# Two buffers and one counter per engine for the row-norm maxima of an attention layer

**Profiler page.** How to read it: one execution, slowest core, us unless ns; L and a number is a source line. 1 busy time by engine, 2 the same in 40 slices (tenths; PEclk the granted TensorE clock), 3 DMA queues, 4 the chain that set the end, 5 groups by cost and what they waited for, 6 DMA issues and landing times. The chain is left out here.

```text
span 2284.7 us, 22568 instructions; the slowest of 8 cores (2258.8 to 2284.7 us)
## 1 busy us (share of the span) xinstructions
PE 1601.7 (70%) x7146; PEld 618.0 (27%) x7240; DVE 638.0 (28%) x1497; ACT 799.1 (35%) x935; POOL 159.1 (7%) x199
## 2 busy tenths in 40 slices
PE   3835888639888279883576755852489998999931
PEld 2411333103332033330111111310134443444300
DVE  1323333233332332323212122356011112111153
ACT  0013666526666267663476800031011101110130
POOL 1010000100001000000000021000112201220000
PEclk9966999859999589995687955875699999999975
DMA  8680323702328013240000002600977603771003
GB/s 102 100 112 1 56 38 56 102 0 38 56 38 120 0 20 56 38 74 1 1 1 1 1 6 41 133 12 6 134 73 73 66 1 37 74 74 19 1 1 147
DMA packets 173473, 109.02 MB, mean 48 GB/s; under 512 B 102478, under 2 KB 163920, under 8 KB 172336
## 3 DMA queue, kind: packets, MB, share of 16 engines
q0 software_dynamic: 167584, 90.65, 31.0%
q1 hardware_dynamic: 5776, 16.91, 2.5%
HBM read 189.07 MB, written 8.65 MB: 87 GB/s over the span
## 5 line engine op out<-in xcount | busy, mean ns | idle before, releaser
L344 ACT ACTIVATE pt<-sp,cbias 128x1024 bf16<-128x1024 f32 (+3 forms) x640 | 622.8, 985 | 299.8 <-PE sp L332 287.8
L372 PE MATMUL op<-pt,vbuf 128*65 128x512 bf16 (+3 forms) x1280 | 368.2, 372 | 135.0 <-DVE pt L353 63.1
L327 PE MATMUL sp<-qbuf,kbuf 64*128 64x512 bf16 (+3 forms) x640 | 236.8, 379 | 2.1 <-DVE cbias L309 2.1
L332 PE MATMUL sp<-qbuf,kbuf 64*128 64x512 bf16 (+3 forms) x640 | 237.1, 379 | 0.0
L719 PE MATMUL gps<-x1b,wgb 128*128 128x512 bf16 x752 | 186.1, 389 | 67.2 <-DMA wub<-wuT 59.9
L736 ACT ACTIVATE sgb<-gps 128x512 bf16<-128x512 f32 x96 | 57.3, 597 | 422.3 <-PE gps L719 422.3
L372 PEld LDWEIGHTS op<-pt,vbuf 128*65 128x65 bf16 x1280 | 119.8, 115 | 263.6 <-issue 220.4
L281 PE MATMUL pp<-qsq,ones_col_bf 128*1 128x512 bf16 x96 | 55.7, 580 | 188.4 <-ACT qsq L279 188.4
L728 PE MATMUL ups<-x1b,wub 128*128 128x512 bf16 x753 | 181.6, 382 | 0.8
L216 PE MATMUL pp<-xstg,wkb 128*128 128x512 bf16 x481 | 144.7, 415 | 48.1 <-DMA xstg<-xfm 42.8
L755 PE MATMUL dps<-hbuf,wdb 128*128 128x512 bf16 x752 | 165.2, 379 | 3.1 <-DVE hbuf L740 2.2
(11 more groups left out here) (89 smaller groups left out, 1185.6 us busy)
## 6 DMA issues: line engine op xcount, KB each, us to landing
xstg<-xfm POOLq DMA_DIRECT2D x32, 1024.0 KB, 9.3
xstg<-xq POOLq DMA_DIRECT2D x16, 1024.0 KB, 8.9
wgb<-wgT POOLq DMA_DIRECT2D x48, 256.0 KB, 4.3
wub<-wuT POOLq DMA_DIRECT2D x48, 256.0 KB, 5.3
xres<-xq SPq DMA_DIRECT2D x32, 256.0 KB, 4.4
yout<-y SPq DMA_DIRECT2D x1, 8192.0 KB, 22.8
wdb<-wdT POOLq DMA_DIRECT2D x1, 6144.0 KB, 44.5
wqb<-wqT POOLq DMA_DIRECT2D x4, 512.0 KB, 13.2
```

The costliest lines, as they stand in the source:

```text
L327: nc.tensor.matmul(sp[buf][:, js * 128: 512], kbuf[pb][0:64, hp * T + kb * 128: hp * T + kb * 128 + 128], qbuf[pb][0:64, hp * TOWN + qbase ...
L332: s_s.inc(nc.tensor.matmul(sp[buf][:, 512 + js * 128: 1024], kbuf[pb][64:128, hp * T + kb * 128: hp * T + kb * 128 + 128], qbuf[pb][64:128 ...
L344: s_exp.inc(nc.scalar.activation(pview, sview, AF.Exp, bias=cbias[pb][:, 0:1]))
L372: lastpv = nc.tensor.matmul(ops[hl][:, js * 128: 512], vbuf[pb][:, kb * VGW + (2 * hp + hl) * 65: kb * VGW + (2 * hp + hl) * 65 + 65], pt[ ...
```

**Old kernel.**

- time before, median of 2 runs: 2323.4 us (2284.13 and 2362.66)
- the profiled execution's own time: 2285.71 us
- its span (slowest core; the cores: 2258.8 to 2284.7): 2284.7 us
- PE matmul busy: 1601.7 us (70%)
- DVE busy: 638.0 us (28%)
- ACT busy: 799.1 us (35%)
- granted PE clock, by core: 0.824 to 0.834

**Task.**

```python
Q, K, V = (proj(Wq), proj(Wk), proj(Wv))
O = _flash_attention(Q, K, V, BLOCK, scale)      # causal softmax(scale * Q K^T) V
x = _layernorm(x + O_merged @ Wo.T, axis=-1)
gate = einsum('bsd,hd->bsh', x, w_gate / 127)
up = einsum('bsd,hd->bsh', x, w_up / 127)
x = _layernorm(x + einsum('bsh,dh->bsd', silu(gate) * up, w_down / 127), axis=-1)
```

**Modification.**

`qsq` becomes two buffers; the sums go by turns to the two PSUM banks `pp[0]` and `pp[1]`; the tile's maximum goes by turns to two places of `mrow`. The one counter becomes three, one for each engine that produces (`s_lnA` for ACT, `s_lnV` for DVE, `s_lnP` for PE; they are those of the later layer norms, made earlier). A square now waits for the matmul two tiles back, a matmul for its square and for the maximum two tiles back, a tile's maximum for its matmul, and the running maximum for the tile's maximum. Number, shapes and order of the instructions of each engine stay as they were.

```diff
         def c_compute(p):
             pb = p % 2
-            nrmp = pp[0][0:1, 0:512]
-            cbp = pp[1][:, 0:1]
+            cbp = pp[0][:, 0:1]
...
-            def norm_max(src_ap, slot):
-                nc.scalar.wait_ge(s_nrm.h, s_nrm.n)
-                s_nrm.inc(nc.scalar.activation(qsq[:, :], src_ap, AF.Square))
-                nc.tensor.wait_ge(s_nrm.h, s_nrm.n)
-                s_nrm.inc(nc.tensor.matmul(nrmp, ones_col_bf[:, :], qsq[:, :],
+            srcs = ([(kbuf[pb][:, ck * T + ts * 512: ck * T + ts * 512 + 512], 0)
+                     for ts in range(NKVS) for ck in range(HPP)] +
+                    [(qbuf[pb][:, cq * TOWN + qs * 512: cq * TOWN + qs * 512 + 512], 1)
+                     for qs in range(NQS) for cq in range(HPP)])
+            mm_of = [0, 0]
+            red_of = [0, 0]
+            for i, (src_ap, slot) in enumerate(srcs):
+                bi = i % 2
+                nrmp = pp[bi][0:1, 0:512]
+                nc.scalar.wait_ge(s_lnP.h, mm_of[bi])
+                s_lnA.inc(nc.scalar.activation(qsq2[bi][:, :], src_ap, AF.Square))
+                nc.tensor.wait_ge(s_lnA.h, s_lnA.n)
+                nc.tensor.wait_ge(s_lnV.h, red_of[bi])
+                s_lnP.inc(nc.tensor.matmul(nrmp, ones_col_bf[:, :], qsq2[bi][:, :],
                                            start=True, stop=True))
-                nc.vector.wait_ge(s_nrm.h, s_nrm.n)
-                s_nrm.inc(nc.vector.reduce_max(mrow[:, 2:3], nrmp, axis=AX.X))
-                nc.vector.wait_ge(s_nrm.h, s_nrm.n)
-                s_nrm.inc(nc.vector.tensor_max(mrow[:, slot:slot + 1],
-                                               mrow[:, slot:slot + 1], mrow[:, 2:3]))
...
+                mm_of[bi] = s_lnP.n
+                nc.vector.wait_ge(s_lnP.h, mm_of[bi])
+                s_lnV.inc(nc.vector.reduce_max(mrow[:, 2 + bi:3 + bi], nrmp, axis=AX.X))
+                red_of[bi] = s_lnV.n
+                nc.vector.wait_ge(s_lnV.h, s_lnV.n)
+                s_lnV.inc(nc.vector.tensor_max(mrow[:, slot:slot + 1],
+                                               mrow[:, slot:slot + 1],
+                                               mrow[:, 2 + bi:3 + bi]))
```

More of the change, by code:

```diff
@@ L114, in build_program @@
         s_out = Sem(st, nc, "s_out")
+        s_lnA = Sem(st, nc, "s_lnA")
+        s_lnV = Sem(st, nc, "s_lnV")
+        s_lnP = Sem(st, nc, "s_lnP")
         nc.vector.memset(consts[:, 0:1], -1.0)
@@ L134, in build_program @@
                  for i in range(2)]
-        qsq = attn_st.enter_context(nc.sbuf_tensor("qsq", [128, 512], BF16))
+        qsq2 = [attn_st.enter_context(nc.sbuf_tensor(f"qsq{i}", [128, 512], BF16))
+                for i in range(2)]
         mrow = attn_st.enter_context(nc.sbuf_tensor("mrow", [1, 8], F32))
@@ L274, in c_compute @@
             nc.vector.wait_ge(s_nrm.h, s_nrm.n)
-            s_nrm.inc(nc.vector.memset(mrow[:, 0:2], 0.0))
-            def norm_max(src_ap, slot):
-                nc.scalar.wait_ge(s_nrm.h, s_nrm.n)
-                s_nrm.inc(nc.scalar.activation(qsq[:, :], src_ap, AF.Square))
-                nc.tensor.wait_ge(s_nrm.h, s_nrm.n)
-                s_nrm.inc(nc.tensor.matmul(nrmp, ones_col_bf[:, :], qsq[:, :],
-                                           start=True, stop=True))
-                nc.vector.wait_ge(s_nrm.h, s_nrm.n)
-                s_nrm.inc(nc.vector.reduce_max(mrow[:, 2:3], nrmp, axis=AX.X))
-                nc.vector.wait_ge(s_nrm.h, s_nrm.n)
-                s_nrm.inc(nc.vector.tensor_max(mrow[:, slot:slot + 1],
-                                               mrow[:, slot:slot + 1], mrow[:, 2:3]))
@@ L289, in c_compute @@
[L289 to L305, removed]
@@ L306, in c_compute @@
-            s_nrm.inc(nc.tensor.matmul(cbp, ones_row_f[:, :], mrow[:, 5:6],
+            nc.vector.wait_ge(s_lnP.h, s_lnP.n)
+            s_lnV.inc(nc.vector.memset(mrow[:, 0:2], 0.0))
+            srcs = ([(kbuf[pb][:, ck * T + ts * 512: ck * T + ts * 512 + 512], 0)
[3 more added lines that the diff above has]
+            mm_of = [0, 0]
@@ new lines, in c_compute @@
+            nc.scalar.wait_ge(s_lnV.h, s_lnV.n)
+            s_lnA.inc(nc.scalar.activation(mrow[:, 4:5], mrow[:, 0:1], AF.Ln))
+            nc.scalar.wait_ge(s_lnA.h, s_lnA.n)
+            s_lnA.inc(nc.scalar.activation(mrow[:, 5:6], mrow[:, 1:2], AF.Ln))
+            nc.vector.wait_ge(s_lnA.h, s_lnA.n)
+            s_lnV.inc(nc.vector.tensor_add(mrow[:, 4:5], mrow[:, 4:5], mrow[:, 5:6]))
+            nc.scalar.wait_ge(s_lnV.h, s_lnV.n)
+            s_lnA.inc(nc.scalar.activation(mrow[:, 6:7], mrow[:, 4:5], AF.Exp, scale=0.5))
@@ L307, in c_compute @@
+            nc.vector.wait_ge(s_lnA.h, s_lnA.n)
+            s_lnV.inc(nc.vector.tensor_scalar_mul(mrow[:, 6:7], mrow[:, 6:7], -1.0))
+            nc.tensor.wait_ge(s_lnV.h, s_lnV.n)
+            s_lnP.inc(nc.tensor.matmul(cbp, ones_row_f[:, :], mrow[:, 6:7],
                                        start=True, stop=True))
-            nc.vector.wait_ge(s_nrm.h, s_nrm.n)
+            nc.vector.wait_ge(s_lnP.h, s_lnP.n)
             s_cb.inc(nc.vector.tensor_copy(cbias[pb][:, :], cbp))
@@ L503, in build_program @@
         y = st.enter_context(nc.sbuf_tensor("y", [128, NCH * TOWN], F32))
-        s_lnA = Sem(st, nc, "s_lnA")
-        s_lnV = Sem(st, nc, "s_lnV")
-        s_lnP = Sem(st, nc, "s_lnP")
         ph_b = ExitStack()
```

**Predicted.** The prediction took the serial bias stages as wholly on the path, then paced by DVE: 1.49 us off each of 96 tiles, 143 us, less 6 us of filling, net 137 off 2284; it predicted 2145 us, range 2115 to 2205.

**Outcome.** The edit saved 6.6% of the run time.

| | before | after |
|---|---|---|
| median of all executions | 2288.5 us (10) | 2142.92 us (13) |
| ratio, 95% interval | | 0.9343 [0.9309, 0.9376] |

The kernel is 6.6% faster, about 150 us.

The account below looks back on a forecast made before the run.

Parts of the forecast that it names:

- All of the stage lies on the path: Four bias stages: each a serial chain of 62 us, 248 us in all, holding up PE at start and end.
- DVE sets the pace: Bias stage with two buffers: DVE's maximum and running maximum, 0.94 to about 1.05 us, taken as 1.0 us a tile.
- another ring: Bias stage: matmul and maximum with hand-overs over one buffer, some 1.5 us for two tiles, shorter than DVE's work.
- Filling the pipe: Each of the four bias stages gives back one filling of the pipe, 1.5 us, 6 us in all.
- The strongest way to no gain: Behind each stage PE's clock falls from 0.81 to 0.54; attention passes return 35 us each, ending at about 2280 us.
- a busier PE would bring the clock back: Bias stage, PE clock 0.54: a busier PE may bring it back a little sooner, worth a few us at most.
- The loads under the stage: Next pass's loads, about 19 us of DMA time under the bias stage, still covered by a stage of some 27 us.

**Why the prediction was right, and where it was off by a tenth.**

**The main cause.** The bias stage before each attention pass was one chain in which square, matmul, maximum and running maximum each waited for the one before, 2.49 us for each of 96 tiles, with the rest of the core waiting for it. With two buffers of each kind and a counter for each engine the steps of neighbouring tiles overlap, and a tile takes 0.89 us. The four stages shrank from 247.9 to 97.1 us on core 4, by 150.8 us, and the whole kernel by the same (ratio 0.9343 [0.9309, 0.9376]; of some 2286 us that is 150).

**All of the stage lies on the path: right.** The prediction took every microsecond of the stage as one of the kernel, since PE, ACT and DVE are held at its start and PE at its end. 150.8 us less in the stages and 150 less in the total bear it out. So does a kernel between the two: with the counters split and single buffers a tile takes 1.56 us, 96 times 0.93 or 89 us less than before, and the kernel came out at 0.9602, 91 us less.

**Both parts of the change are needed: not said, and shown.** The prediction credited "two buffers". Two buffers and two banks under the old single counter gave nothing (0.9997 [0.9973, 1.0021], step 2.49 us). Split counters with single buffers gave 4.0% (step 1.56). Split counters with only the second bank (1.56) or only the second square buffer (1.52) gave hardly more than that (3.8%; about 4.6% in one execution); all three together gave 6.6%. What a second buffer brings depends on which other ring is still closed. The Trainium skill, "Perfetto Trace Analysis", section "Matmuls", advises to rotate independent matmul groups through different PSUM banks, so that the reading of one overlaps the next group's matmuls; here the step gained from it only with the second square buffer beside it: with it the rotation took the step from 1.52 to 0.89 us, without it the step stayed at 1.56.

**DVE sets the pace: right in kind, mis-sized.** The prediction took 1.0 us a tile, from a lower bound of 0.94 that it got by adding the running maximum's full 0.15 us to the 0.79 us between its start and the maximum's. Measured: 0.89. The next maximum starts 0.10 us behind the start of the running maximum, 0.05 before its recorded end; no wait stands between the two, as the next maximum doesn't need the running one. That is 96 times 0.11, about 11 us of gain more than forecast. That DVE is the limit was shown by leaving the running maximum out of the tile: the step fell to 0.78 us, and DVE began to wait for PE. There the ring over the square buffer closes, at 1.56 us for two tiles. The prediction named another ring (matmul and maximum over the bank, some 1.5 us for two tiles), but rightly put the rings below DVE's own work, 1.78 for two. The Trainium skill, "VectorE: DVE Perf Modes", section "The DRAIN you can't avoid", says that the next operation does not start until the pipe is empty, and that one that is not held starts earlier. The running maximum and the next maximum, with no wait between them, fit the second part. The maximum and its running maximum, with a wait between them and 0.10 us idle, tell nothing on the first, since the wait alone would hold the second one.

**Filling the pipe: about right, but a head start was overlooked.** The prediction gave back 1.5 us in each stage, 6 us. Measured, 96 times 1.60 us, 153.6, less the 150.8 that came out, is 2.8 us. Two things lie in that. With one wait added, so that each stage's first square waits for the memset again, the four stages took 102.0 us, 145.9 less than before, so that 7.7 us were given back; 1.1 of them are three single tile steps of 1.24 to 1.26 us, and the rest is 1.65 a stage, near the forecast. What the prediction left out is that only DVE waits for the memset now: in the later three stages the first squares and matmuls run under DVE's last copies of the attention output, up to 4 us ahead, and that takes off 4.9 us (97.1 against 102.0; the fourth stage 24.0 against 25.6).

With both terms corrected the sum is 137 + 11 + 3, 151 us off 2284, or 2133; off the 2286 us of the kernel before it is 2135, and the ratio gives 2136. The prediction's own sum comes to 2147, of which it made 2145, some 10 us above that. That the median over all executions, 2142.92, lies closer to 2145 is chance.

**The strongest way to no gain: did not happen.** The prediction named passes slowed by PE's clock behind each stage, which would have given back 35 us each. The fourth pass took 223.5 us at a granted clock of 0.81, before 223.6 at 0.81. The stretches between the stages of core 4 add up to 706.4 us, before 717.6, but the cores of the kernel before differ among themselves as much (705.0 on core 5), and cores 4 to 7 after it lie between 701 and 717, so nothing is read into that. The forecast that a busier PE would bring the clock back wasn't borne out in the stage: 0.50 in the fourth before and after, though PE's busy share rose from 23% to 56%.

**The loads under the stage: right.** The prediction held that the shorter stage still covers the loads of the next pass. In the first stage they filled 0.27 of 62 us of DMA time on core 4, now 0.65 of 25.6; both are about 17 us, so they still fit. The fourth stage has none (0.00).

**What to carry to other kernels.**

When a chain of small steps over three engines stands on the path, list its rings: over each buffer, over each bank, over the counter, and the busiest engine's own work. The step is the longest of them, and as long as one long ring stays closed, opening the others pays little. Two buffers on one counter are no pipeline, and a counter for each engine without second buffers is half of one. Then look at the engine that paces the loop: leaving out an operation of 0.15 us with its hand-over gave 0.11 us a tile here, until the next ring closed; and look at what the first operations of a stage really need, since work that doesn't need the slow engine's last results can start under them.

**What the runs showed that was not expected.**

- A matmul with two waits starts at different distances. With its maximum last it started 0.15 us behind it; with its square last (waited for first, the maximum's wait, met by then, behind it) 0.25 us behind it; in the kernel before, with one wait, 0.14 us behind the square. The Trainium skill, "Perfetto Trace Analysis", section "Identifying Dependency Chains", says that an instruction that waits for several engines may get separate semaphore instructions ahead of it. The trace agrees: with one square buffer and two banks, PE's queue records two of them, 0.05 us each, at 151.3 and 151.4 us, ahead of the matmul at 151.50, and one only in the kernel before. So the 0.11 us are the second wait, taken up only after the first is met. That exchanging the two would save them wasn't tried.
- The profile named the maximum as releaser in both cases, also where the one waited for was over long before.
- In the first, third and fourth stage one tile step took 1.24 to 1.26 us in place of 0.89, on every core at the same tile (the 14th, 5th and 17th step), and in the second stage none did, which is why that one is 0.4 us shorter than the third and fourth. DVE sits idle there (0.33 us on core 4, in the fourth stage), and the profile shows nothing that it waited for. The cause stays open:

```profile
928.48 0.15 DVE L301 TENSOR_TENSOR mrow<-mrow 1x1 f32<-1x1 f32 x1
928.95 0.68 DVE L298 TENSOR_REDUCE mrow<-pp 1x1 f32<-1x512 f32 x1 [0.33 <-issue]
```

- A stage with PE busy for 56% of the time, in pieces of 0.58 us, was granted the lower clock level (0.50) just as with 23%.
